# The last stage of a two-layer kernel: second norm moved to ScalarE, gamma and beta to VectorE, copies of two tiles joined, the delay chain in one run

**Trace summary.** How to read it: one execution, slowest core, us unless ns; L and a number is a source line. 1 busy time by engine, 2 the same in 40 slices (tenths; PEclk the granted TensorE clock), 3 DMA queues, 4 the chain that set the end, 5 groups by cost and what they waited for, 6 DMA issues and landing times. The chain is left out here.

```text
span 1306.8 us, 29951 instructions
## 1 busy us (share of the span) xinstructions
PE 1245.4 (95%) x9114; PEld 999.9 (77%) x9114; DVE 1070.6 (82%) x2050; ACT 918.6 (70%) x1555; POOL 761.2 (58%) x817
## 2 busy tenths in 40 slices
PE   6999999996999999999999999999999999898986
PEld 4777777774788887787878878787888887787865
DVE  5878888885988988979977988879988976688887
ACT  4778888884777776777677677777677776876740
POOL 3766666562665665665656666656665623576670
PEclk9999999997999999999999999999999999999998
DMA  5411010101977776776777777767777784100004
GB/s 125 110 29 30 28 32 28 32 16 28 219 181 174 179 177 161 187 171 162 179 175 171 177 177 162 184 168 166 189 174 176 183 186 107 39 28 25 18 1 129
DMA packets 126150, 159.57 MB, mean 122 GB/s; under 512 B 20840, under 2 KB 59504, under 8 KB 126064
## 3 DMA queue, kind: packets, MB, share of 16 engines
q1 hardware_dynamic: 124974, 158.16, 50.1%
q10 hardware_dynamic: 1090, 0.43, 0.1%
HBM read 152.25 MB, written 6.29 MB: 121 GB/s over the span
## 5 line engine op out<-in xcount | busy, mean ns | idle before, releaser
L1036 DVE TENSOR_TENSOR e_m<-e_pu,raw 128x1024 f32<-128x1024 f32 x256 | 309.9, 1211 | 95.5 <-ACT e_pu L1099 67.8
L1099 ACT ACTIVATE e_pu<-e_pu 128x1024 f32<-128x1024 f32 x256 | 258.6, 1010 | 161.1 <-PE e_pu L1135 158.9
L1109 ACT CAST e_mh<-e_m 128x1024 fp32r<-128x1024 f32 x256 | 268.1, 1047 | 47.5 <-DVE e_m L1036 46.0
L955 POOL TENSOR_TENSOR e_ml<-e_m,e_mh 128x1024 fp32r<-128x1024 f32 x80 | 193.0, 2415 | 125.3 <-ACT e_mh L1109 125.1
L1041 DVE TENSOR_TENSOR e_ml<-e_m,e_mh 128x1024 fp32r<-128x1024 f32 x176 | 238.7, 1356 | 21.6 <-ACT e_mh L1109 20.9
L1133 PE MATMUL e_pu<-r_xh,wuh 128*128 128x512 f32 x528 | 215.2, 408 | 2.8 <-PEq L208 1.9
L1144 PE MATMUL e_py<-e_mh,wdh 128*128 128x512 f32 x528 | 208.4, 395 | 3.0 <-ACT held L1086 3.0
L1134 PE MATMUL e_pu<-r_xh,wul 128*128 128x512 f32 x528 | 209.3, 396 | 0.0
L1135 PE MATMUL e_pu<-r_xl,wuh 128*128 128x512 f32 x528 | 209.3, 396 | 0.0
L1145 PE MATMUL e_py<-e_mh,wdl 128*128 128x512 f32 x528 | 209.2, 396 | 0.0
L1148 PE MATMUL e_py<-e_ml,wdh 128*128 128x512 f32 x528 | 168.2, 397 | 1.0 <-DVE e_ml L1041 0.4
(11 more groups left out here) (228 smaller groups left out, 2356.8 us busy)
## 6 DMA issues: line engine op xcount, KB each, us to landing
raw<-gates_scratch SPq DMA_DIRECT2D x512, 256.0 KB, 4.3
x_res<-in_x_dram SPq DMA_DIRECT2D x64, 64.0 KB, 1.8
xcT<-in_ctxT_dram SPq DMA_DIRECT2D x64, 64.0 KB, 2.0
held<-in_ctx_dram SPq DMA_DIRECT2D x32, 128.0 KB, 2.1
out_dram<-t_res SPq DMA_DIRECT2D x16, 256.0 KB, 2.3
raw<-in_L_ffn_W_up_dram SPq DMA_DIRECT2D x4, 512.0 KB, 4.3
raw<-in_L_ffn_W_down_dram SPq DMA_DIRECT2D x4, 512.0 KB, 5.9
gates_scratch<-raw SPq DMA_DIRECT2D x16, 128.0 KB, 2.3
```

Of the source, the lines that this page charges most:

```text
L955: nc.gpsimd.tensor_tensor(flat(ml[k][:]), flat(m[k][:]), flat(mh[k][:]).bitcast(F32), ALU.subtract).then_inc(m_low[1], 1)
L1036: nc.vector.tensor_tensor(flat(m[r % 3][:]), flat(pu[r % 3][:]), flat(gt[i % SPREAD]), ALU.mult).then_inc(gated, 1)
L1099: nc.scalar.activation(flat(pu[k][:]), flat(pu[k][:]), ACT.Silu).then_inc(silued, 1)
L1109: nc.scalar.copy(flat(mh[k][:]), flat(m[k][:])).then_inc(m_high, 1)
```

**Timings so far.**

- time, median of 3: 1307.05 us (1306.04 to 1310.28)
- profiled execution: its own time, its span: 1308.58 us, 1306.8 us
- busy share of the span: PE / DVE / ACT / POOL: 95% / 82% / 70% / 58%
- mean granted TensorE clock: 0.984
- first pf matmul of `tail` to the last VectorE operation before `ternary`: roughly 1105 to 1278 us

**Task.**

```python
    x = x + _L0_xattn_ref(...)
    x = x + _L0_ffn_ref(...)
    x = x + _L1_xattn_ref(_layernorm(x, axis=-1), ctx_1024, ctx_1024, ...)   # changed stage
    x = x + _L1_ffn_ref(_layernorm(x, axis=-1), ...)

    def _L1_xattn_ref(query, key, value, Wq, bq, Wk, bk, Wv, bv, Wo, bo):
        ...                                   # Q, K, V: linear projections, 16 heads
        corr = jnp.fft.irfft(Qf * jnp.conj(Kf), n=Lx, axis=2)
        corr_mean = corr.mean(axis=-1)
        top_w, top_idx = jax.lax.top_k(corr_mean, top_k)      # 4 delays per sequence and head
        top_w = jax.nn.softmax(top_w, axis=-1)
        for i in range(top_k):
            ...                               # V rolled by the delay, times its weight, summed
        out = _linear(out, Wo, bo)

    def _L1_ffn_ref(x, weight, ln_gamma, ln_beta):
        xn = (x - mu) * jax.lax.rsqrt(var + LN_EPS) * ln_gamma + ln_beta   # "second norm"
        gamma = jnp.max(jnp.abs(xn))          # one largest value over everything
        ...                                   # then a matmul with ternary weights
```

**Modification.** The subtract-and-scale of the second norm moves from VectorE to ScalarE, in the form x * rstd + (-mean * rstd); GpSimd makes the offset with two more small operations. Gamma and beta move from ScalarE to VectorE, in front of the largest value and in the same step. The projections of both tiles of a pair go to one PSUM tensor of two banks, and each of the three copies out of it takes both tiles; one signal per pair replaces two. The product of queries and keys on GpSimd comes a step later and first in its list, its sum and the correlation a step later too. VectorE's delay chain, spread over two steps before, stands in one step, and the transpose of its weights opens the step after. The pipeline has one step fewer.

```diff
-    STEPS = N + 14
+    STEPS = N + 13
...
+        neg = sb("l_neg", [P, 2, 2])
+        offset = sb("l_offset", [P, 2, 2])
...
-        pq = [psum(f"l_pq{i}", [P, 3, D]) for i in range(2)]
+        pq = psum("l_pq", [P, 2, 512])[:, :, 0:3 * D].rearrange("p j (c d) -> p j c d", d=D)
...
             def _(pool):
                 for s in range(STEPS):
+                    if on(s, 3):
+                        n = s - 3
+                        pool.wait_ge(q_out, n + 1)
...
                     if on(s, 9):
...
                         gated(n, 1).then_inc(mixed, 1)
-                    if on(s, 2):
-                        n = s - 2
-                        pool.wait_ge(q_out, 2 * n + 2)
...
                     if on(s, 11):
...
+                        nc.gpsimd.tensor_scalar(neg[:, n % 2], mv[:, n % 2, :, 0], -1.0, None, ALU.mult)
                         nc.gpsimd.tensor_scalar(ve[:, n % 2], mv[:, n % 2, :, 1], 1e-3, None, ALU.add).then_inc(rooted, 1)
...
+                        pool.wait_ge(rooted, 3 * n + 2)
+                        nc.gpsimd.tensor_tensor(offset[:, n % 2], neg[:, n % 2], rstd[:, n % 2], ALU.mult).then_inc(rooted, 1)
...
             def _(dve):
                 for s in range(STEPS):
-                    marking, weighing = group(s, 7), group(s, 8)
-                    if marking is not None:
-                        top_of(marking)
-                        shift(marking)
-                        mark(marking)
-                    if weighing is not None:
-                        keep(weighing)
+                    g = group(s, 8)
+                    if g is not None:
+                        top_of(g)
+                        shift(g)
+                        mark(g)
+                    if on(s, 11):
...                                             # x_res += py
                     if on(s, 0) and s >= 2:
...                                             # norm_in
-                    if weighing is not None:
-                        add_up(weighing)
-                    if on(s, 11):
...
-                    if weighing is not None:
-                        invert_sum(weighing)
                     if on(s, 11):
...                                             # bn_stats, bn_aggr
-                    if weighing is not None:
-                        scale(weighing)
-                    if marking is not None:
-                        choose(marking)
...
+                    if g is not None:
+                        choose(g)
+                        keep(g)
+                        add_up(g)
+                        invert_sum(g)
+                        scale(g)
-                    if on(s, 3):
+                    if on(s, 4):
...                                             # sum of the products
-                    if on(s, 12):
-                        n = s - 12
-                        dve.wait_ge(rooted, 2 * n + 2)
-                        at_least(dve, z_turned, n - 1)
-                        for j in range(2):
-                            ins = nc.vector.tensor_scalar(zn[:, n % 2, j, :], x_res[:, 2 * n + j, :], mv[:, n % 2, j, 0:1],
-                                                          rstd[:, n % 2, j:j + 1], ALU.subtract, ALU.mult)
-                        ins.then_inc(z_normed, 1)
-                    if on(s, 14):
-                        n = s - 14
+                    if on(s, 13):
+                        n = s - 13
+                        cols = slice(2 * n * P, 2 * (n + 1) * P)
+                        dve.wait_ge(z_turned, n + 1)
+                        nc.vector.tensor_scalar(xnT[:, cols], pt[:].rearrange("p j t -> p (j t)"), cst["ln_gamma"][:], cst["ln_beta"][:],
+                                                ALU.mult, ALU.add).then_inc(z_out, 1)
                         dve.wait_ge(z_out, n + 1)
...                                             # largest value
             def _(act):
                 for s in range(STEPS):
+                    g = group(s, 9)
+                    if g is not None:
+                        act.wait_ge(w_turned, g + 1)
...                                             # cT
                     if on(s, 1):
...                                             # xf
+                    k = group(s, 8)
+                    if k is not None:
+                        act.wait_ge(shifted, k + 1)
+                        nc.scalar.activation(e[:], e[:], ACT.Exp).then_inc(exped, 1)
                     if on(s, 10):
...                                             # oT
+                    if g is not None:
...                                             # cf
+                    if on(s, 12):
+                        n = s - 12
+                        act.wait_ge(rooted, 3 * n + 3)
+                        at_least(act, z_turned, n - 1)
+                        for j in range(2):
+                            ins = nc.scalar.activation(zn[:, n % 2, j, :], x_res[:, 2 * n + j, :], ACT.Identity,
+                                                       bias=offset[:, n % 2, j:j + 1], scale=rstd[:, n % 2, j:j + 1])
+                        ins.then_inc(z_normed, 1)
+                    if on(s, 2):
+                        n = s - 2
...
+                        act.wait_ge(projected, n + 1)
+                        nc.scalar.copy(qkv[:, n % SLOTS, :, 1:4, :], pq)
+                        nc.scalar.copy(qkv[S:, n % SLOTS, :, 0, :], pq[0:S, :, 1, :])
+                        nc.scalar.copy(qkv[0:S, n % SLOTS, :, 0, :], pq[S:, :, 1, :]).then_inc(q_out, 1)
-                    for j in range(2):
...                                             # the same three copies for each tile j, after its own pq[j]
-                    if on(s, 13):
-                        n = s - 13
-                        act.wait_ge(z_turned, n + 1)
-                        nc.scalar.activation(xnT[:, 2 * n * P:2 * (n + 1) * P], pt[:], ACT.Identity,
-                                             bias=cst["ln_beta"][:], scale=cst["ln_gamma"][:]).then_inc(z_out, 1)
...
             def _(pe):
                 for s in range(STEPS):
...                                             # py
+                    g = group(s, 9)
+                    if g is not None:
+                        pe.wait_ge(weights, g + 1)
+                        at_least(pe, w_out, g)
+                        nc.tensor.transpose(pw, w[:].rearrange("p b d -> p (b d)"), cst["ident"][:]).then_inc(w_turned, 1)
...                                             # pf, po, pt
-                    g = group(s, 8)
                     if g is not None:
-                        pe.wait_ge(weights, g + 1)
...                                             # transpose of w: was here, between pt and pq
+                        pe.wait_ge(w_out, g + 1)
                         at_least(pe, c_out, g)
+                        for i in range(2):
+                            ins = nc.tensor.matmul(pab[:, i, :], cst["dft"][:, i * P:i * P + P], cT[:], start=True, stop=True)
+                        ins.then_inc(c_transformed, 1)
+                    if on(s, 2):
+                        n = s - 2
+                        pe.wait_ge(f_out, n + 1)
+                        at_least(pe, q_out, n)
+                        for j in range(2):
+                            nc.tensor.matmul(pq[:, j, 0, :], xf[:, n % 2, j, 0, :], cst["w1T"][:, 0, :], start=True, stop=False)
...
-                    g = group(s, 6)
+                    k = group(s, 7)
...                                             # correlation
```

More of the change, by code:

```diff
@@ L1337, in _ @@
                 for s in range(STEPS):
+                    if on(s, 3):
+                        n = s - 3
+                        pool.wait_ge(q_out, n + 1)
+                        at_least(pool, summed, n - 1)
+                        nc.gpsimd.tensor_tensor(pp[:, n % 2], qkv[:, n % SLOTS, :, 1, :].unsqueeze(1).to_broadcast([P, 2, 2, D]),
+                                                qkv[:, n % SLOTS, :, 0:4:2, :].rearrange("p j c d -> p c j d"),
+                                                ALU.mult).then_inc(products, 1)
                     if on(s, 9):
@@ L1354, in _ @@
                         at_least(pool, z_normed, n - 1)
+                        nc.gpsimd.tensor_scalar(neg[:, n % 2], mv[:, n % 2, :, 0], -1.0, None, ALU.mult)
                         nc.gpsimd.tensor_scalar(ve[:, n % 2], mv[:, n % 2, :, 1], 1e-3, None, ALU.add).then_inc(rooted, 1)
-                        pool.wait_ge(rooted, 2 * n + 1)
+                        pool.wait_ge(rooted, 3 * n + 1)
                         nc.gpsimd.tensor_tensor(rstd[:, n % 2], ve[:, n % 2], cst["mhalf"][:].to_broadcast([P, 2]),
                                                 ALU.pow).then_inc(rooted, 1)
+                        pool.wait_ge(rooted, 3 * n + 2)
+                        nc.gpsimd.tensor_tensor(offset[:, n % 2], neg[:, n % 2], rstd[:, n % 2], ALU.mult).then_inc(rooted, 1)
                     if s == 6:
@@ L1368, in _, with top_of, shift, mark @@
```

(126 more changed lines are left out.)

**After the run.** Run time stayed within half a per cent, down by 0.33%.

The changed kernel takes 1303.49 us (median of 8 runs, 1301.68 to 1304.68). The kernel before, run beside it, has a median of 1310.03 us over 8 runs that spread from 1302.56 to 1310.96. The ratio of the two is estimated at 0.9967, 95% interval 0.9953 to 0.9982: faster by about 4.3 us, somewhere between 2.4 and 6.1. Because the runs of before spread so far, gains are told here by such ratios, and where the time went by the two traces. The profiled execution has a span of 1301.6 us, 5.2 us less than before.

A forecast was written before the change was run, and what follows sets the result against it. The prediction took TensorE as the limit in the tail between delay chains. From 1307 us it took 18 (about 17 for eight groups, about 1 for one pipeline step less) and added 4: 1293 us, range 1282 to 1304.

The forecast's parts named there:

- Eight groups: Delay chain in the tail: 2.2 us taken back for each group's chain step, about 17 us over all eight.
- The chain's wait, where all stages run: TensorE's 1.98 us wait for VectorE's last chain operation: most of it and the slow matmuls after should go, 2.2 us.
- The joined copies: Fill: a pair's projection waits until both tiles before are copied out, lengthening steps; 4 us taken off together with GpSimd.
- One pipeline step less: Whole pipeline: one step fewer was to save about 1 us.
- GpSimd near TensorE's pace: GpSimd, 8.14 us busy of 10, gets two more operations near 223 ns per pair; within the 4 us taken off.
- The rival of 1319 us: GpSimd or VectorE's long chain step limits every step, 0.3 us over some 40, chain's wait kept; slower at all: 0.06.

**Why the prediction was too large.**

The main cause of the outcome: putting the delay chain in one run, with product, sum, correlation and transpose a step later, is worth about 10 us (alone, added to the kernel before, it gave a ratio of 0.9922), and the joined copies of two tiles take about 5 of them back (with the copies apart again the changed kernel's ratio goes from 0.9967 to 0.9928). The moved norm, on top of the chain in one run, is worth nothing that the times resolve (1297.63 us with it and the copies apart, 1296.93 us without it). The prediction expected 14 us: 17 for the chain, 1 for the shorter pipeline, 4 taken off.

In what follows the stage is timed from its first matmul to the first instruction of the stage behind it, and cut into the fill (the first 8 steps of TensorE, in which the pipeline starts), 4 steps between, the full stretch (19 steps, in which all stages run) and the drain (from the last pair's first matmul on).

- **Eight groups: the step that failed.** The prediction took back 2.2 us for each of the eight groups of the delay chain, 17 us. Only four of their chain steps lie in the full stretch, and there TensorE's wait for the chain's weights did shrink: with the chain in one run alone these four waits fell from 2.0 to 0.43 us, while the other four together were 3.84 us before and 4.00 us then (1.50, 0.62, 0.41 and 1.31 against 2.16, 0.64, none and 1.20). That run was 8.1 us faster in the full stretch, 1.8 us in the fill, where two waits for VectorE (0.59 and 0.88 us) went with the later sum and correlation, and 1.7 us in the drain, and it lost 1.1 us between the fill and the full stretch, where one wait was followed by matmuls at a granted clock of 0.64. So the chain's term was 10.5 us in the traces (172.6 to 162.1 us for the stage), not 17.
- **The chain's wait, where all stages run: the right mechanism; the size per group is in part luck.** The prediction said that the wait of 1.98 us for the chain's weights would mostly go, and a little of the slow matmuls behind it, 2.2 us per group. In the full stretch the four waits of 2.0 us became four of 0.67 us in the changed kernel (5.3 us), and two of the four chain steps, which had lasted 8.5 us instead of 6.9 with matmuls at about half speed behind the wait, no longer do so (3.2 us). That is 8.5 us, and the stretch became 8.2 us shorter, 2.1 us per group. The sum fits, its parts do not: the wait gave back 1.3 us and not nearly 2, the clock 0.8 and not "a little". The prediction read one chain step of 8.49 us and took it for all; how many of the four are slow is not fixed (two in the trace of the kernel before, one in that of the kernel with the norm moved and GpSimd's root put first, whose waits are as long). That last run also shows where the wait came from: with the norm gone from VectorE and the chain still in two steps TensorE waited 1.96 us, so it was the order of the chain and not VectorE's load.
- **The joined copies: the right place, too small.** The prediction took off 4 us for GpSimd and the joined copies together. The copies alone cost 6.3 us in the traces (161.4 us with the copies apart, 167.7 as changed), 4.8 of it in the fill, where a step takes 3.5 us in place of about 2.5. Three large copies use less of ScalarE than six small ones (1.53 against 2.0 us per pair), but they put projection and copying one after the other: TensorE stands 0.84 us per step. The Trainium skill, Perfetto Trace Analysis, section Optimizing Tensor Performance, asks that independent matmul groups rotate through PSUM banks so that the copying of one overlaps the next group's matmuls; the trace agrees with that 0.84 us. The same page, section Optimizing Scalar/DVE Operations, says that larger operations help where the engine is saturated, and that breaking them up helps where it is not but makes others wait: in the fill ScalarE was busy 13.7 us of 24 in the changed kernel, and breaking up was what helped.
- **One pipeline step less, 1 us: not seen.** The drain was 38.1 us against 37.9. With the chain in one run alone it was 36.1 us, with one step more; the moved norm took 1.9 us of that back. In the late drain this is GpSimd: its list takes 2.63 us per pair without a pause, and a step of TensorE 2.63 us in place of 2.18.
- **GpSimd near TensorE's pace: no harm in the full stretch.** It was busy 71.3 us of 86 there, and TensorE 83.3. The rival of 1319 us, a new limit in every step, did not come true here. With the norm moved alone something like it did, 1325.31 us, but by a ring of waits between ScalarE and GpSimd and not by the load of either.

Added one after the other, in the traces: chain -10.5, norm -0.7, copies +6.3, together -4.9 us for this stage (172.6 to 167.7), beside a ratio of 0.9967, 4.3 us. The -0.7 of the norm holds about 1.6 us that is the clock's: behind the same wait of 2.16 us one step took 4.5 us at the lower clock in the trace without the moved norm, and 2.9 us at full clock in the trace with it.

What stays open: what the chain's own order and the later product, sum and correlation are worth apart, which was not tried; why the drain did not get longer when the norm was moved and the chain left in two steps (38.0 against 37.9 us); and how the joined copies alone would act on the kernel before, which was not tried either.

**What to carry to other kernels.**

Count the saving of a periodic wait only over the periods in which that wait is seen to be the same: in this pipeline of 32 pairs and 45 or 46 steps, only four of eight groups were of that kind. Read more than one of these periods before pricing them: two of the four here were 1.6 us longer than the others. Before joining evictions of two buffers, look for the stretch in which matmul and eviction alternate with nothing between, and price the lost overlap there, not the saved instructions. When an operation moves to another engine's list, follow the ring of waits through all lists once round: its length, not any engine's load, can set the step.

**What the runs showed of the hardware.**

- After an idle time of about 2 us TensorE sometimes resumed at the lower clock and sometimes not: before the change, of four equal waits (1.98 to 1.99 us), two were followed by matmuls that took 1.03 and 1.01 us where 0.60 is usual (granted clock 0.55 and 0.56 in the 3.8 us behind the waits, close to the level of 1.2 instead of 2.4 GHz), and these steps took 8.5 us instead of 6.9. Of four waits of 1.96 to 1.97 us in the kernel with the norm moved and GpSimd's root first, one was. Of two waits of 2.16 us, each the first in its kernel, one was (0.64) and one was not (1.00). The changed kernel's waits of 0.67 us were all followed by full speed.
- A VectorE operation on 128x2 elements from two SBUF tensors (the offset made by VectorE) took 0.15 to 0.16 us in the 17 cases in which no GpSimd operation ran beside it, and 0.58 to 1.25 us in the 15 cases in which it started during a GpSimd operation on two SBUF tensors. Beside GpSimd's product it ended with that operation, to within 0.03 us (1163.47 and 1163.46 us in one case). The Trainium skill, SBUF — State Buffer, section Who interferes with whom, says that a VectorE instruction with two SBUF inputs contends with a GpSimd instruction that reads SBUF; this trace agrees with its 0.16 against 0.58 to 1.25 us.
- A GpSimd operation on 128x2 elements took 0.19 to 0.24 us, and 0.71 us as a power: four small operations make 1.37 us of the 2.63 us that a pair costs GpSimd in the drain.
